# Score matmuls of the attention: the middle image over all 108 query places, the outer two in 64 and 44 of them

## The edit

The middle image (i = 1) is now first and writes all 108 places; the first image is loaded in columns 0 to 63 and added to partitions 0 to 63, the third in columns 64 to 107 and added to partitions 64 to 107. The one-image group is as before. The number of instructions and the moving operand of each are as before.

```diff
+HALF = P // 2
...
+                whole = n == NG
                 for c in range(CD):
-                    for i in range(n // SEQ):
+                    for i, top, end in ((1, 0, NG), (0, 0, HALF), (2, HALF, NG)) if whole else ((0, 0, n),):
                         own = g % 2 * OWN + i
                         for b in range(QUART):
                             quad = slice(b * BLOCK, (b + 1) * BLOCK)
                             at = Q_AT + own * NG - i * SEQ
-                            last = mm(low[0:n, b, c * 2 * SEQ:(c + 1) * 2 * SEQ].rearrange("p (s k) -> p s k", s=2),
-                                      q_pad[quad, c, at:at + n], km[quad, c, :, own * SEQ:(own + 1) * SEQ],
-                                      start=i == 0, stop=i == n // SEQ - 1)
+                            last = mm(low[top:end, b, c * 2 * SEQ:(c + 1) * 2 * SEQ].rearrange("p (s k) -> p s k", s=2),
+                                      q_pad[quad, c, at + top:at + end], km[quad, c, :, own * SEQ:(own + 1) * SEQ],
+                                      start=i == 1 or not whole, stop=i != 1 or not whole)
                 last.then_inc(S["score_done"], 1)
```

## The computation

```python
def _L0_attn_ref(x, ...):                 # x: 64 images, 36 tokens, 256 wide
    q = (x @ q_w.T + q_b).reshape(B, S, 16, 16).transpose(0, 2, 1, 3)
    k = ...; v = ...                      # 16 heads of 16 dimensions
    scores = jnp.einsum('bhqd,bhkd->bhqk', q, k) / scale
    masked = (col > row) | (row - col >= min(WINDOW, S))
    scores = jnp.where(masked[None, None], -jnp.inf, scores)
    attn = jax.nn.softmax(scores, axis=-1)
    ...
```

## The kernel as it stood

| what | value |
|---|---|
| time, median of 3 runs | 521.56 us (521.5 to 521.74) |
| profiled execution, own time | 523.25 us |
| its span in the trace | 521.4 us |
| TensorE matmul (PE) busy | 491.1 us, 94% |
| TensorE weight load (PEld) busy | 429.6 us, 82% |
| VectorE / ScalarE / GpSimd busy | 49% / 37% / 41% |
| granted TensorE clock, mean | 0.996 |

### Profiler output for the unedited kernel

One profiled execution on the slowest core, in us unless ns is written; L12 is line 12 of the kernel. 1 busy time (PEld: TensorE's weight loads), 2 busy tenths in 40 slices (PEclk: granted clock), 3 DMA queues, 4 the chain that ended last, 5 costly groups with the idle time before them and its releaser, 6 DMA issues.

```text
span 521.4 us, 13891 instructions
## 1 busy us (share of the span) xinstructions
PE 491.1 (94%) x4749; PEld 429.6 (82%) x4750; DVE 257.6 (49%) x694; ACT 192.9 (37%) x503; POOL 211.4 (41%) x273
## 2 busy tenths in 40 slices
PE   5998998999989998978999999999999999999997
PEld 4777877887878877766778888999999999999886
DVE  0554674667657757755345483233333333333192
ACT  1123343433442434343534432343434343434221
POOL 1236474555635656553337770123232323232200
PEclk9998999999999999999999999999999999999999
DMA  8821200149000000000562343121222222221392
GB/s 272 223 61 43 63 2 12 52 121 389 3 1 2 3 2 3 2 3 1 202 255 105 112 149 95 47 80 61 82 61 82 61 79 64 82 61 52 115 356 105
DMA packets 36242, 46.45 MB, mean 89 GB/s; under 512 B 11105, under 2 KB 31746, under 8 KB 35810
## 3 DMA queue, kind: packets, MB, share of 16 engines
q1 hardware_dynamic: 30370, 33.55, 20.2%
q0 software_dynamic: 3792, 10.51, 5.8%
q10 hardware_dynamic: 2032, 1.74, 1.0%
HBM read 31.70 MB, written 14.08 MB: 88 GB/s over the span
## 4 chain that ended last, share of the span: by engine, by line
PE 85%; DVE 4%; POOL 3%; issue 2%; DMA 2%; ACT 1%; SPq 1%; DVEq 0%; ACTq 0%; POOLq 0%
PE low L868 15%; PE high L879 14%; PE low L673 11%; PE high L567 9%; PE bank L514 6%; PE bank L818 6%; PE low L607 4%; PE high L632 3%; PE low L663 2%; PE low L621 2%; PE low L649 2%; DMA arena<-in_patch 2%; PE bank L539 2%; PE low L858 2%; PE low L514 1%
## 5 line engine op out<-in xcount | busy, mean ns | idle before, releaser
L1557 POOL DMA_INDIRECT away<-routed,etok x43 | 48.9, 1138 | 126.6 <-DVE routed L1409 126.6
L868 PEld LDWEIGHTS low<-routed,arena 128*128 128x128 f32 x688 | 83.4, 192 | 3.7 <-issue 1.6
L868 PE MATMUL low<-routed,arena 128*128 128x128 f32 x688 | 83.9, 275 | 1.2 <-ACT routed L1049 1.2
L879 PE MATMUL high<-arena,routed 128*128 x344 | 81.2, 379 | 0.0
L879 PEld LDWEIGHTS high<-arena,routed 128*128 128x128 f32 x344 | 62.1, 190 | 6.7
L1057 ACT ACTIVATE routed<-low,be1c 128x128 f32<-128x128 f32 x172 | 49.2, 368 | 20.1 <-issue 18.3
L1409 DVE TENSOR_TENSOR routed<-high,arena 128x256 f32<-128x256 f32 x43 | 18.3, 425 | 75.2 <-PE high L879 75.2
L567 PE MATMUL high<-x_all,wattn 128*128 128x216 f32 (+1 forms) x264 | 53.4, 350 | 1.6 <-ACT x_all L928 1.4
L567 PEld LDWEIGHTS high<-x_all,wattn 128*128 128x128 f32 x264 | 46.5, 194 | 3.3 <-ACT x_all L928 2.1
L973 ACT ACTIVATE arena<-low,cols 128x256 f32<-128x256 f32 x68 | 26.7, 476 | 55.9 <-PE low L673 55.8
L1489 POOL TENSOR_TENSOR arena<-arena,smax 108x576 f32<-108x576 f32 (+1 forms) x22 | 31.9, 1452 | 31.1 <-DVE smax L1109 31.1
(11 more groups left out here) (160 smaller groups left out, 777.9 us busy)
## 6 DMA issues: line engine op xcount, KB each, us to landing
routed<-slots SPq DMA_DIRECT2D x43, 132.0 KB, 2.2
we<-in_we SPq DMA_DIRECT2D x1, 4096.0 KB, 16.6
arena<-in_we SPq DMA_DIRECT2D x1, 4096.0 KB, 12.1
we<-away SPq DMA_DIRECT2D x9, 256.0 KB, 5.5
arena<-away SPq DMA_DIRECT2D x9, 256.0 KB, 5.8
out_acc<-resid SPq DMA_DIRECT2D x9, 256.0 KB, 6.6
slots<-pad SPq DMA_DIRECT2D x8, 132.0 KB
tokw<-in_w SPq DMA_DIRECT2D x4, 256.0 KB, 4.3
```

Of the source, the lines that this page charges most:

```text
L868: last = mm(bank[2 + G.par][:, c * P:(c + 1) * P], up_w[G.par][:, k, c * P:(c + 1) * P], xe_t[G.par][:, k, :], start=k == 0, stop=k == CD - 1)
L879: last = mm(bank[6 + G.par][:, 0:D], ehid_t[G.par][:, c, :], we2[:, ds(e * (CH * D) + c * D, D)], start=c == 0, stop=c == CH - 1)
L1557: G_.indirect_dma_start(out=away, out_offset=bass.IndirectOffsetOnAxis(ap=etok[G.r][:, 0:1], axis=0), in_=eout[G.r][:, :], in_offset=None) ...
```

## A guess before measuring

The prediction took TensorE to bound the kernel during the attention. Shorter score loads were to save 4.7 us, about a quarter returning as waits, leaving 3.5 us saved: 518.0 us, range 512.5 to 525.0 us.

## On the chip

New time over old: 1.0047, so close to no change.

The changed kernel takes 523.96 us (median of 20 runs, 522.23 to 528.49), the kernel before 521.75 us (20 runs, 521.37 to 523.7). The ratio is 1.0047, with a 95% interval of 1.0024 to 1.0069: slower by about half a per cent, where 518.0 us was forecast.

| mean granted clock of the run | runs of the changed kernel | time, us |
|---|---|---|
| 1.000 | 5 | 522.23 to 522.51 |
| 0.996 to 0.997 | 7 | 523.30 to 524.02 |
| 0.993 | 2 | 524.17, 525.80 |
| 0.990 | 3 | 526.44 to 527.21 |
| 0.987 | 3 | 528.39 to 528.49 |

A forecast was written before the change was run, and what follows sets the result against it.

The forecast's parts named there:

- TensorE bounds the attention, and the score matmuls lie on the chain: During the attention, TensorE's lines follow one another in the chain of waits; the score matmuls have 4% of it.
- The load of the stationary columns sets the pace of the scores: In the scores, 27 ns per pair of load and matmul was taken to be set by loading 108 columns.
- 32 of 48 pairs go from 27 to 20 ns: In each group's scores, pairs with shortened loads save 7 ns each: 0.22 us a group, 4.7 us over 21 groups.
- the floor by the 72 moving columns: In the scores, the unchanged moving columns limit the gain, so shortened pairs were put at 20 ns, between 13 and 27.
- A quarter of the saving comes back as waits: Behind the scores, transposes need their results, so waits on other engines cut the 4.7 us saved to 3.5 us.
- The sum held nothing for the change of width: The forecast sum, 4.7 us saved less about a quarter, had no cost for switching between 108 and 64 columns.
- the way to a slower kernel: Within each group, three new borders at 0.15 us cost 9.5 us against 4.7 saved: 526.4 us; chance of slower 0.22.

## Review

### Why the prediction was wrong

The change was forecast to save 3.5 us, and the kernel became 2.2 us slower (523.96 against 521.75 us). The main cause is that loads and starts of products stop at every change of the loaded columns between 108 and 64 or 44 (a border). There are three in each group, at about 0.17 us each, and they ate all that the shorter loads gave: at the full clock the change costs 0.65 us (522.36 against 521.71 us). The other 1.6 us of the measured 2.2 us are TensorE's clock, which fell to half for a stretch in 15 of 20 runs; what brings those falls stays open. Against the forecast of 518.0 us that is 4.4 us too much at the full clock and 1.6 us of clock.

- *TensorE bounds the attention, and the score matmuls lie on the chain.* Right. With the scores 0.45 us shorter in each of 21 groups (all images in 64 and 44 columns, no change of width) the kernel took 515.71 us at the full clock, 6.6 us less than the changed kernel.
- *The load of the stationary columns sets the pace of the scores, not the 72 moving columns or the issue.* Right. With one image of three loaded in 72 instead of 108 columns and nothing else changed but the order of the images, the kernel took 519.44 us, where 519.5 us was worked out for it from the pace of the loads.
- *32 of 48 pairs go from 27 to 20 ns, 4.7 us in all.* The size was wrong, on the low side: the floor by the 72 moving columns was put on each pair, but products on columns 0 to 63 and 64 to 107 run at once. In the trace 16 such pairs start within 143 ns, 9 ns each. Without the borders about 0.5 us a group would have been saved, some 10 us in all; this is an estimate: the 1.29 us that a group's scores take, less three times 0.17 us for the borders, is 0.78 us against the 1.30 of before.
- *A quarter of the saving comes back as waits, since the transposes behind the scores need their results.* The change saved nothing that could come back. The transposes right behind the scores take the probabilities of the group before; those after them wait for VectorE's mask, which reads the scores. With one image of three loaded in 72 columns 2.3 of 2.5 us arrived in the time, with all images in 64 and 44 columns 6.0 of 9.6 us (at the full clock, against the kernel before).
- *The sum held nothing for the change of width.* This is the step that failed. The borders stood only in the way to a slower kernel, at 0.15 us each, and the sum put them at nothing without a reason. In the trace 183 ns pass from the last start of 108 columns to the first of 64, and 151 ns from the last of 44 to the next of 108, where rounds of 108 columns follow every 95 ns. A group's scores took 1.29 us instead of 1.30, and VectorE's mask, which waits for them, began 0.05 us later. With two of the three borders taken out by the order of the products alone, the same 48 pairs took 0.96 us and the kernel 520.35 us; with none, 0.84 us.
- *The way to a slower kernel, 526.4 us, by 0.15 us for each border.* Right in its mechanism, and wrong in its balance: the borders cost about what was said, 0.17 us each (two fewer were 0.33 us), some 10 us in all, but the products in 64 and 44 columns gave back as much, where 4.7 us was put down, so that the two nearly cancel: 0.65 us at the full clock.
- *The clock was not in the prediction.* The page of the kernel before showed one slice below full clock and the forecast passed over it. With the new scores the clock fell in 15 of 20 runs, with the scores of before in 12 of 36. In five steps TensorE waits 1.0 us for the mask behind the scores, and four of the seven falls that the traces show lie in that wait; the others lie behind other waits. The borders alone don't bring the falls: with the three borders kept and all columns loaded, none of six runs had one (526.36 us), and with no border and light loads 6 of 10 had. Whether it is the loaded columns or the length of the work that matters isn't settled. With four matmuls of constants put into the 1.0 us waits, the changed kernel's median went from 523.96 to 522.71 us, and 5 of 12 runs still had a fall.

### What to carry to other kernels

When small matmuls are packed on the array, count the changes of tile width in the stream before counting columns: here one change cost as much as one to two rounds of four products. In this kernel it was better to cut every product to the same half width, even with a third more instructions (64 pairs in 0.84 us against 48 in 1.29), than to mix widths; or to shorten loads within one width, as 108 to 72 columns did without any stop. And look at what waits for the result: what the shorter scores gave arrived only as far as VectorE's mask could start sooner. Look at the clock over many runs, too: here it fell more often with the lighter scores, for a reason that is open, and what that cost shows only in the spread.

### What the runs showed of the hardware

- Two column halves of the array take products at once: a round of eight, each of 32 rows by 64 or 44 columns with 72 moving, comes every 62 ns (in the kernel with one border, and in the first half of a group in the one with none), while a round of four of 108 columns takes 95 ns.
- 108 and 72 loaded columns follow each other without a stop; 108 and 64 do not, nor 44 and 108: no load runs for 0.06 to 0.09 us at each change, and a change costs about 0.17 us in all (two fewer in a group made its scores 0.33 us shorter).
- The granted clock fell from 2.4 to 1.2 GHz in some waits of 1.0 us behind scores of 0.8 to 1.3 us, and not in others of the same length. With 216 columns loaded over the three images it fell in 15 of 20 runs, with 324 in 12 of 36; whether the columns are the reason is not shown. Runs of the changed kernel lie 6.1 us apart between a clock of 1.000 and of 0.987.
